# Normalised tokens turned by VectorE and DRAM, and all products of six terms made in parts, in a fused attention and feed-forward kernel

### What is the reference?

```python
def _layernorm(x, axis=-1, eps=1e-05):
    m = jnp.mean(x, axis=axis, keepdims=True)
    v = jnp.var(x, axis=axis, keepdims=True)
    return (x - m) / jnp.sqrt(v + eps)
# attention: 16 heads of 16, scale = 16 ** -0.5
qkv = x @ qkv_w + qkv_b
qkv = qkv.reshape(b, n, 3, H, D)
q, k, v = jnp.moveaxis(qkv, 2, 0)
attn = jnp.einsum('bnhd,bmhd->bhnm', q, k) * scale
attn = jax.nn.softmax(attn, axis=-1)
out = jnp.einsum('bhnm,bmhd->bnhd', attn, v).reshape(b, n, c)
out = out @ proj_w + proj_b
# feed-forward: the weights are w_int / 127
gate = jnp.einsum('bsd,hd->bsh', x, wg)
up = jnp.einsum('bsd,hd->bsh', x, wu)
h = jax.nn.silu(gate) * up
return jnp.einsum('bsh,dh->bsd', h, wd)
# together
xn = _layernorm(x, axis=-1)
x = x + attention(xn, qkv_w, qkv_b, proj_w, proj_b) + feed_forward(xn, w_gate, w_up, w_down)
```

### What does the change do?

- The schedule of a row: the transposes (xn) are gone from step 3, and the projection, q and k each take one step from 3 to 8; q 1 and k 1, which were made together in step 8, have a step each. The maxima's transposes move from slot 1 to slot 0, after the scores of that slot.
- The tokens: GpSimd writes the normalised tokens in blocks, VectorE transposes blocks of 32 by 32, four transfers write them to DRAM and one brings them back as channels by tokens (xn_wide), from where ScalarE and GpSimd split them in steps 2 and 3. The raw tokens are loaded by four transfers so that the blocks fall into place. The first row's tokens are still transposed by TensorE.
- Products: q 1, k 1 and both halves of the projection are made in parts as well. ScalarE takes one part and VectorE adds the other; for the projection GpSimd adds the part that ScalarE took to the residual. Of every such product ten twelfths come ahead of the transposed scores, one between them and the scores, and one behind the scores.
- Transfers: the high parts of q and k are written twice to DRAM, so that a stack of three parts is loaded by one transfer in place of two; SyncE's order and the steps of the statistics are laid anew.

```diff
-SPREADS = 2
-STACK_LOADS = 8
+SPREADS = 4
+STACK_LOADS = 4
 HIGH_AT = (0, 1)
+
+HIGHS_IN_DRAM = (slice(0, 3, 2), slice(1, 3))
+LOW_IN_DRAM = (1, 0)
...
-    (2, 0, "up", 5, 0, (1,)), (2, 0, "gate", 5, 0, (0,)), (2, 1, "max", 1, 0, (2,)),
-    (3, 0, "xn", 0, 1, (1,)), (3, 0, "xn", 1, 1, (2,)),
-    (4, 0, "proj", 0, -1, (0, 1)),
-    (5, 0, "q", 0, 1, (2, 1)),
-    (6, 0, "k", 0, 1, (0, 2)), (6, 1, "max", 2, 0, (1,)),
-    (7, 0, "proj", 1, -1, (0, 1)),
-    (8, 0, "q", 1, 1, (2,)), (8, 0, "k", 1, 1, (0,)),
-    (9, 0, "down", 0, 0, (1, 2)),
-    (10, 0, "down", 1, 0, (0, 1)), (10, 1, "max", 3, 0, (2,)),
+    (2, 0, "up", 5, 0, (1,)), (2, 0, "gate", 5, 0, (0,)), (2, 0, "max", 1, 0, (2,)),
+    (3, 0, "proj", 0, -1, (2, 1)),
+    (4, 0, "q", 0, 1, (0, 2)),
+    (5, 0, "k", 0, 1, (1, 0)),
+    (6, 0, "proj", 1, -1, (2, 1)), (6, 0, "max", 2, 0, (0,)),
+    (7, 0, "q", 1, 1, (2, 0)),
+    (8, 0, "k", 1, 1, (1, 2)),
+    (9, 0, "down", 0, 0, (0, 1)),
+    (10, 0, "down", 1, 0, (1, 2)), (10, 0, "max", 3, 0, (0,)),
     (11, 0, "up", 0, 1, (1,)), (11, 0, "gate", 0, 1, (0,)),
     (12, 0, "up", 1, 1, (2,)), (12, 0, "gate", 1, 1, (1,)),
     (13, 0, "up", 2, 1, (0,)), (13, 0, "gate", 2, 1, (2,)),
-    (14, 0, "up", 3, 1, (1,)), (14, 0, "gate", 3, 1, (0,)), (14, 1, "max", 0, 1, (2,)),
+    (14, 0, "up", 3, 1, (1,)), (14, 0, "gate", 3, 1, (0,)), (14, 0, "max", 0, 1, (2,)),
     (15, 0, "v", 0, 1, (2, 1)),
...
-ENDS = {"proj": (6, 0), "up": (0, 1)}
-
-PART_TERMS = 6
-
-TOGETHER = {("up", i): ("gate", i) for i in range(KH)} | {("q", 1): ("k", 1)}
-
-IN_PARTS = (("v", 0), ("v", 1), ("q", 0), ("k", 0))
+ENDS = {"up": (0, 1)}
+
+TWELFTHS = 12
+
+TOGETHER = {("up", i): ("gate", i) for i in range(KH)}
+
+IN_PARTS = tuple((kind, i) for kind in ("v", "q", "k", "proj") for i in range(2))
...
-STATS_AT = ((5, 1), (6, 1), (7, 1), (10, 1))
+STATS_AT = ((8, 1), (9, 1), (9, 2), (10, 1))
 AVERAGE_AT = (10, 2)
 
-RESID_AT = ((8, 0), (9, 2))
+RESID_AT = ((8, 0), (9, 0))
 
 ROW1_STATS_AT = ((4, 2), (5, 1), (5, 2), (6, 1))
 ROW1_AVERAGE_AT = (13, 2)
+
+
+TURN_AT = ((13, 1), (14, 1))
+ROW1_TURN_AT = ((0, 1), (0, 2))
+
+TOKENS_SPLIT_AT = ((2, 2), (3, 1))
...
+        xn_blocks = sb("xn_blocks", [P, C // 32, NT, 32])
+        xn_wide = xn_blocks[:, :, :, :].rearrange("p b t r -> p (b t r)").rearrange("p (k n) -> p k n", k=KC)
...
-                sp.dma_start(xn[:, :, :], x_rows[at]).then_inc(x_in, 16)
+                for q in range(NT):
+                    sp.dma_start(xn[32 * q:32 * (q + 1), :, :], x_blocks[at, q]).then_inc(x_in, 16)
+
+            def turn(at):
+
+                sp.wait_ge(turn_done, KC * at)
+                places = x_turned.rearrange("(b r) (q n) -> q r b n", r=32, q=NT)
+                for q in range(NT):
+                    sp.dma_start(places[q], xn[32 * q:32 * (q + 1), :, :].rearrange("p t c -> p (t c)").rearrange(
+                        "p (b n) -> p b n", n=P)).then_inc(turned_out, 16)
+                sp.wait_ge(turned_out, 16 * NT * at)
+                sp.dma_start(xn_wide, x_turned.rearrange("(k p) n -> p k n", p=P)).then_inc(turned_in, 16)
...
+                mine = to[P * i:P * (i + 1)]
+                if row.like == -1:
+                    sp.wait_ge(act_done, count(row, first_on_act, kind=kind, index=i))
+                else:
+                    sp.wait_ge(split_high, len(SPLITS) * row.at + SPLITS.index((kind, i)) + 1)
+                high = qk_parts[i][:, which, HIGH_AT[which], :].bitcast(F32)
+                sp.dma_start(mine[:, HIGHS_IN_DRAM[which]],
+                             high.unsqueeze(1).broadcast_to([P, 2, TOK])).then_inc(spread[i], 16)
                 if row.like == -1:
                     sp.wait_ge(dve_free, count(row, freed_by_dve, kind=kind, index=i))
                 else:
                     sp.wait_ge(split_low, len(SPLITS) * row.at + SPLITS.index((kind, i)) + 1)
-                sp.dma_start(to[P * i:P * (i + 1)], qk_parts[i][:, which, :, :].bitcast(F32)).then_inc(spread[i], 16)
+                sp.dma_start(mine[:, LOW_IN_DRAM[which]],
+                             qk_parts[i][:, which, 1 - HIGH_AT[which], :].bitcast(F32)).then_inc(spread[i], 16)
...
-                    for stack, parts, high in ((q_stack, q_spread, 0), (k_stack, k_spread, 1)):
+                    for stack, parts in ((q_stack, q_spread), (k_stack, k_spread)):
                         both = parts[P * (g // 2):P * (g // 2 + 1)].rearrange("(p r e d) a n -> r e (d a) p n", p=2, r=2,
                                                                              e=2)[:, g % 2]
                         first = HALF * half
-                        sp.dma_start(stack[first:first + 2 * HD, 2 * g:2 * g + 2].bitcast(F32),
+                        sp.dma_start(stack[first:first + STACK, 2 * g:2 * g + 2].bitcast(F32),
                                      both[half]).then_inc(stack_in[g], 16)
-                        sp.dma_start(stack[first + 2 * HD:first + STACK, 2 * g:2 * g + 2].bitcast(F32),
-                                     both[half, high::2]).then_inc(stack_in[g], 16)
...
+                if row.like == -1:
+
+                    sp.wait_ge(dense_done, count(row, any_chunk, kind="xn", index=1))
+                    load_x(1)
+                elif row.has(2):
+                    if row.like == 0:
+                        turn(1)
+                    load_x(row.at + 2)
...
-            def normalise(number):
+            def normalise(row, number):
                 pool.wait_ge(const_pool, 1)
                 pool.wait_ge(rstd_done, number + 1)
+                if row.like >= 0:
+
+                    pool.wait_ge(split_low, len(SPLITS) * row.at + SPLITS.index(("xn", 1)) + 1)
                 for t in range(NT):
-                    nc.gpsimd.tensor_scalar(xn[:, t, :], xn[:, t, :], moments[:, t, 0:1], rstd[:, t:t + 1],
+                    nc.gpsimd.tensor_scalar(xn_blocks[:, :, t, :], xn[:, t, :].rearrange("p (b r) -> p b r", r=32), moments[:, t, 0:1], rstd[:, t:t + 1],
...
+            def add_projection(row, chunk):
+
+                i = chunk[3]
+                pool.wait_ge(act_free, count(row, freed_by_act, chunk))
+                pool.wait_ge(dve_free, count(row, freed_by_dve, chunk))
+                both = resid[:, 2 * i:2 * i + 2, :]
+                nc.gpsimd.tensor_tensor(both, p_part[:, i, :].rearrange("p (t c) -> p t c", t=2), both, ALU.add
+                                        ).then_inc(projected, 1)
...
+                elif kind == "proj":
+                    if row.like > 1:
+
+                        act.wait_ge(projected, KC * (row.at - 2) + i + 1)
+                    nc.scalar.activation(halves(p_part[:, i, :]), bank, ACT.Copy).then_inc(act_free, 1)
...
-            def split_into_high(row, chunk, n):
-
-                _, _, kind, i, _, _ = chunk
-                wait_freed(act, row, chunk)
+            def split_into_high(row, item, n):
+
+                kind, i = item
                 if kind == "xn":
-                    high = xn_t[0][:, i, :]
+                    act.wait_ge(turned_in, 16 * (row.at + 1))
+
+                    act.wait_ge(dense_done, count(row, any_chunk, kind="gate", index=KH - 1))
+                    both, high = xn_wide[:, i, :], xn_t[0][:, i, :]
                 else:
+                    wait_freed(act, row, chunk_named(row.like, kind, i))
+                    both = whole[:, WHOLE_AT[kind, i], :]
                     which = 0 if kind == "q" else 1
                     high = qk_parts[i][:, which, HIGH_AT[which], :]
 
                     act.wait_ge(spread[i], 16 * SPREADS * (row.at + 1))
-                nc.scalar.activation(high, whole[:, WHOLE_AT[kind, i], :], ACT.Copy).then_inc(split_high, 1)
+                nc.scalar.activation(high, both, ACT.Copy).then_inc(split_high, 1)
...
+            def turn_blocks(half, number):
+                dve.wait_ge(xn_done, NT * (number + 1))
+                n = C // 64
+                nc.vector.transpose(xn[:, 2 * half:2 * half + 2, :].rearrange("p t c -> p (t c)"),
+                                    xn_blocks[:, n * half:n * (half + 1), :, :].rearrange("p b t r -> p (b t r)")
+                                    ).then_inc(turn_done, 1)
...
+                if kind == "proj":
+                    dve.wait_ge(dense_done, count(row, any_chunk, chunk))
+
+                    dve.wait_ge(dve_free, count(of_row(row, -1), freed_by_dve, kind="down", index=i))
+                    both = resid[:, 2 * i:2 * i + 2, :]
+                    nc.vector.tensor_tensor(both, part.rearrange("p (t c) -> p t c", t=2), both, ALU.add
+                                            ).then_inc(dve_free, 1)
+                    return
...
-            def product_in_parts(row, chunk, last):
+            def product_in_parts(row, chunk, part):
+
+
 
                 _, _, kind, i, _, _ = chunk
                 if kind == "v":
                     terms = [(h, a, b, k) for h in range(2) for a, b in SPLIT for k in range(KC)]
```

(110 more changed lines are left out.)

71 lines of the change are left out of this document (28 added, 43 removed).

### What does the profiler show before the change?

How to read it: one execution, slowest core, us unless ns; L and a number is a source line. 1 busy time by engine, 2 the same in 40 slices (tenths; PEclk the granted TensorE clock), 3 DMA queues, 4 the chain that set the end, 5 groups by cost and what they waited for, 6 DMA issues and landing times.

```text
span 598.5 us, 13746 instructions
## 1 busy us (share of the span) xinstructions
PE 573.7 (96%) x4844; PEld 336.0 (56%) x4844; DVE 453.7 (76%) x575; ACT 417.8 (70%) x572; POOL 285.9 (48%) x271
## 2 busy tenths in 40 slices
PE   7888999999999999999999999999999999998896
PEld 6555456554755556554665557565665557554443
DVE  5887777788678777888777887788778787788742
ACT  3745765887577866878667866788758876687563
POOL 3165436634465525744465534844367444253120
PEclk9999899999999999999999999999999999999999
DMA  8790165121922146222842138221661219320101
GB/s 277 234 148 12 36 171 151 45 66 66 252 57 55 54 146 155 53 53 83 190 133 52 38 110 206 54 54 54 169 160 33 48 55 227 93 55 20 55 2 37
DMA packets 38608, 59.18 MB, mean 99 GB/s; under 512 B 6320, under 2 KB 21680, under 8 KB 38576
## 3 DMA queue, kind: packets, MB, share of 16 engines
q1 hardware_dynamic: 38576, 58.75, 37.8%
HBM read 37.23 MB, written 20.97 MB: 97 GB/s over the span
## 4 chain that ended last, share of the span: by engine, by line
PE 84%; DVE 7%; DMA 3%; ACT 2%; issue 2%; SPq 1%; DVEq 0%; ACTq 0%
PE dense L1184 29%; PE o_bank L1158 19%; PE st_bank L1125 14%; PE s_bank L1142 11%; PE dense L1213 6%; DVE neg_max L909 5%; PE dense L1168 2%; PE dense L1276 1%; ACT probs L759 1%; DMA probs<-in_L_attn_qkv_w 1%; PE dense L1284 1%; DMA k_spread<-qk_parts 1%; DMA k_stack<-k_spread 1%; ACT raw_d L776 0%; PE st_bank L1142 0%
## 5 line engine op out<-in xcount | busy, mean ns | idle before, releaser
L909 DVE TENSOR_REDUCE neg_max<-s_bank 128x2 f32<-128x1024 f32 x250 | 305.2, 1221 | 75.0 <-PE s_bank L1142 73.0
L759 ACT ACTIVATE probs<-st_bank 128x1024 f32<-128x1024 f32 x250 | 256.6, 1026 | 111.3 <-PE st_bank L1125 108.7
L1158 PE MATMUL o_bank<-probs,v_ones 128*32 128x512 f32 x1024 | 136.8, 606 | 0.0
L1125 PE MATMUL st_bank<-q_stack,k_stack 50*128 50x512 f32 x500 | 118.3, 468 | 5.3 <-ACT probs L759 4.6
L1142 PE MATMUL s_bank<-k_stack,q_stack 48*128 48x512 f32 x500 | 107.0, 422 | 4.5 <-DVE neg_max L909 3.5
L1125 PEld LDWEIGHTS st_bank<-q_stack,k_stack 50*128 50x128 f32 x500 | 47.2, 184 | 110.3 <-ACT probs L759 68.0
L671 POOL TENSOR_TENSOR gated<-gated,hid 128x512 f32<-128x512 f32 x48 | 61.6, 1284 | 44.3 <-DVE gated L931 34.7
L677 POOL TENSOR_TENSOR hid_tl<-gated,hid_th 128x512 fp32r<-128x512 f32 x48 | 61.8, 1287 | 36.7 <-ACT hid_th L855 36.7
L1142 PEld LDWEIGHTS s_bank<-k_stack,q_stack 48*128 48x128 f32 x500 | 47.6, 185 | 27.4 <-DVE neg_max L909 20.7
L1184 PE MATMUL dense<-xn_tl,w_uh 64*128 64x512 f32 x176 | 61.9, 391 | 0.0
L1184 PE MATMUL dense<-xn_tl,w_gh 64*128 64x512 f32 x176 | 61.9, 391 | 0.0
(11 more groups left out here) (155 smaller groups left out, 842.4 us busy)
## 6 DMA issues: line engine op xcount, KB each, us to landing
q_spread<-qk_parts SPq DMA_DIRECT2D x16, 512.0 KB, 3.7
k_spread<-qk_parts SPq DMA_DIRECT2D x16, 512.0 KB, 3.7
q_stack<-q_spread SPq DMA_DIRECT2D x64, 128.0 KB, 3.1
k_stack<-k_spread SPq DMA_DIRECT2D x64, 128.0 KB, 3.3
q_stack<-q_spread SPq DMA_DIRECT2D x64, 64.0 KB, 3.2
k_stack<-k_spread SPq DMA_DIRECT2D x64, 64.0 KB, 3.3
resid<-in_L_attn_x SPq DMA_DIRECT2D x16, 256.0 KB, 3.7
out<-resid SPq DMA_DIRECT2D x15, 256.0 KB, 2.2
```

What stands on the lines that cost most here:

```text
L759: nc.scalar.activation(probs[:, s % 2, 2 * half:2 * half + 2, :], transposed_bank(row, s, half)[:, :, :], ACT.Exp, scale=SCALE).then_inc(e ...
L909: nc.vector.tensor_reduce(neg_max[:, g % 2, :, NT * pair + qt], score_bank(row, half)[:, :, :], AX_X, ALU.max, negate=True).then_inc(max_d ...
L1125: done = nc.tensor.matmul(transposed_bank(row, s, half)[:, r, :], k_stack[rows, pair, P * kt:P * (kt + 1)], q_stack[rows, pair, :], start= ...
L1158: done = nc.tensor.matmul(o_bank[32 * j:32 * (j + 1), :], v_ones[:, kt, 8 * (g // 2) + 2 * j + g % 2, :], probs[:, (s - 1) % 2, j, :], sta ...
```

### How fast was the old version?

| | before |
|---|---|
| median of 3 runs | 601.63 us (600.79 to 606.14) |
| the profiled execution | 600.41 us, span 598.5 us |
| TensorE matmul busy | 573.7 us (96%) |
| VectorE busy | 453.7 us (76%) |
| ScalarE busy | 417.8 us (70%) |
| GpSimd busy | 285.9 us (48%) |
| chain of waits | TensorE 84%, VectorE 7%, DMA 3%, ScalarE 2%, issue 2% |
| DMA queue 1 | 58.75 MB, 37.8% of 16 engines |
| granted TensorE clock | 0.997 of full speed |

### Faster or slower?

The kernel now needs 1.5% less time.

| | before | after |
|---|---|---|
| median | 602.18 us (600.79 to 606.14) | 593.28 us (591.02 to 594.56) |
| the profiled execution | 600.41 us, span 598.5 us | 593.17 us, span 591.3 us |
| TensorE matmul busy | 573.7 us | 561.3 us |
| VectorE busy | 453.7 us | 466.7 us |
| GpSimd busy | 285.9 us | 303.2 us |

The ratio is 0.9845, with a 95% interval of 0.9804 to 0.9885: 1.5% faster.

The account below looks back on a forecast made before the run. TensorE was taken to set the end (96% of the span busy, 84% of the chain of waits). Transposes, balance and row 0's delay gave 601.6 - 7.0 - 5 + 1.5 = 591 us, 8 in 10 between 582 and 601.

Parts of the forecast that it names:

- first step: Step 3 of a row: removing eight token transposes from TensorE saves 1.0 us in each of seven rows, 7.0 us.
- the transposes lay straight on the path: TensorE, seven rows prepared ahead: the eight token transposes, 1.0 us a row, come straight off the time, 7.0 us.
- The balance: Steps 3 to 8, one product each: about half of 1.4 us a row beyond the transposes, 0.7 x 7 = 5 us.
- The fear of VectorE: VectorE's added 2.8 us between dependent maxima, with token splits: 2.5 us new waits a row, about 612 us; slower 0.12.
- The delay of the turned tokens in row 0: Row 0, tokens through DRAM: two serial transfers of about 4 us, room about 8 us; 1 to 2 us lost once.

### Why was the prediction right in the time and wrong in its first step?

**The main cause.** The changed kernel took 593.28 us for 602.18, ratio 0.9845, where 591 us was predicted, with 582 to 601 as the range. The cause is a shorter row: where six steps held the transposes, four single products and one step with two, each of them now holds one product, made in parts. From one row to the next TensorE went from 69.06 to 66.62 us, and five rows of the loop gave 12.2 us. Steps 3 to 8 took 3.69, 4.19, 4.10, 3.97, 4.37 and 5.20 us before, 25.52 in all, and 3.61, 4.24, 3.65, 3.99, 3.60 and 3.66 after, 22.75 in all; the other ten steps lost 0.3 us net. By products: the step of the transposes and the step that q 1 and k 1 shared took 8.89 us, and q 1 and k 1 with a step each take 7.26, which is 1.6 us less; the two projection steps went from 8.56 to 7.60, 1.0 less; q 0 and k 0 give the other 0.2. These shares are read from the timelines and were not measured one by one. What runs show by themselves is that leaving out transposes alone gives nothing, and that the gain holds only as long as VectorE's additions stand where the maxima don't wait for them.

**That the transposes lay straight on the path (7 us) was wrong.** The prediction took their 1.0 us in the timeline as time that the row would lose with them. With six of the eight taken out of the kernel before and all else left, the time was 601.07 us, ratio 1.0 (0.9978 to 1.0022), and the step was 3.69 us as it had been. TensorE waited 0.47 us for ScalarE's exponentials in their place, and its next weight load waited for VectorE's maximum. A step has two exponentials of 1.03 us and the takes of a gate and an up product (0.59 and 0.60) on ScalarE, and two maxima of 1.22 us on VectorE, and it does not get below some 3.5 to 3.7 us with whatever little TensorE has in it. The trace of the kernel before had this in it: in its last row step 3 holds no transposes, and took the same 3.69 us, with TensorE waiting 0.88 us for the exponentials. The transposes stood in a gap. Their going is worth something only because a projection of six terms moved into the place, and because q 1 and k 1, together 5.20 us in one step, could so have a step each (3.60 and 3.66 us).

**The balance (0.7 us a row) was right in kind and too small.** Beyond the 1.0 us of the transposes the prediction gave the even steps half of the 1.4 us that it saw, for fear of VectorE; a row lost 2.4 us in all. It put all of that down to evenness. The projection products themselves also became shorter: made in parts, the same 24 matmuls take 1.5 us of TensorE's timeline for 1.8. In the last row, which has no transposes, no q and no k in either kernel and so nothing to spread, the two projection steps went from 8.57 to 7.68 us, as much as in the other rows. So this part of the gain is not the balance's, and no run made the projection in parts alone.

**The fear of VectorE was too large.** VectorE did get the 2.8 us a row, two turns of 0.69 and two additions of 0.68. They cost little: step 9 takes 5.18 us for 4.97. A detail of the change that the prediction did not weigh keeps it so: the additions stand behind the second maximum of a step. Put back behind the first one, the kernel took 598.88 us, ratio 0.9957, and a row 67.8 us, 1.2 more: in step 5 and step 9 an addition and a transposition of the output (0.69 and 0.70 us) then stood between two maxima, and TensorE waited 0.42 us for the second of these. With the last two twelfths of each product both behind the scores a row took 0.3 to 0.7 us more. That is a second, smaller part.

**The delay of the turned tokens in row 0 (1 to 2 us) was put too small.** The prediction let row 0 gain 1.7 us as the other rows and lose 1.5 by the delay. It took 70.89 us, 1.8 more than before and 4.3 more than a row of the loop. ScalarE waited 1.2 us for the turned tokens there, TensorE had no projection to fill the step with, since there is no row before, and then waited 1.30 us for ScalarE; behind that it had 0.51 of its clock from 71.5 to 75 us. In a kernel with the high parts of q and k written once ScalarE waited 0.8 us, the clock did not fall there, and row 0 took 68.04 us, 1.4 more than a row of the changed kernel's loop. So the delay by itself may well be of the forecast size; what came on top with the lower clock was not in the term.

**What the prediction left out** were the other transfers. The changed kernel moved 74.47 MB on its queue for 58.75. At the start the load of row 1's tokens stood ahead of the first q and k, whose high parts were written twice: the first stack landed late, TensorE idled for 2.96 us, had 0.58 of its clock for the next 4 us, and row 0 began 4.3 us later. With the tokens' load moved behind the first q and k the wait was gone and row 0 began at 55.39 us for 58.74; the kernel took 587.99 us, ratio 0.9817 (0.9747 to 0.9888), which is not clearly apart from 0.9845. In row 6 the store of half of the residual went to the queue behind the next row's stack loads, its reload had to wait for it, and a step took 7.52 us for 4.4. With the order of before for these two transfers it took 4.22 us and the kernel 585.62 us, ratio 0.9742 (0.9696 to 0.9788): below the 591 us that were forecast. In the profiled executions the two places off the loop cost 4.3 and 3.7 us; no run had both put right, and other executions of the same orders show that either figure can be some 2 to 3 us smaller.

**That the time came near the forecast is in part luck.** The forecast had 12 us of gain in the rows 0 to 6 and 1.5 us of loss. Measured were 12.2 us in the rows 1 to 5 and 2.2 in row 7, which the forecast had left as it was, against losses of 4.3 at the start, 1.8 in row 0 and 0.9 in row 6, of which it had only row 0's.

The Trainium skill, DMA: Bandwidth & Descriptors, section "Queues, rings and completion order", says that each DMA engine takes the descriptors of a ring in their order. By that rule the store waits for what was issued ahead of it; the trace agrees, with 5.5 us from issue to landing behind four loads of a stack against 2.1 us for the same store put ahead of them.

What stays open: why row 6 had the longest step. In row 5 the same reload was issued 428.55 - 423.49 = 5.1 us behind its store and GpSimd began with it 4.3 us later, and in row 6 it was 5.5 and 5.4 us. The margin in the loop was small, and these 1.5 us used it up, but what slowed the transfers there was not isolated. Also not isolated is how the gain divides between the even steps and the projection made in parts: only the 1.2 us of VectorE's order and the 0.3 to 0.7 us of the twelfths were measured by themselves. Of row 7's 2.2 us, 1.5 stand in steps 3 to 8; what gave the rest stays open.

### What carries over to other kernels?

An instruction group that sits on the busiest engine's timeline is not for that reason worth its length: look at whether the step it stands in has a floor from the other engines (here about 3.6 us of exponentials and maxima), if possible in an iteration that lacks the group, and count its removal only if other work can move into the place. An engine that gets more work need not slow a kernel, if the new work stands where no one waits for what comes behind it; the same additions one maximum earlier cost 1.2 us of 67. When a change adds traffic, follow the first and the last iterations and each store whose buffer is loaded again, as that is where the queue's order shows.

### What did the runs show of the hardware?

Idle stretches of TensorE cost more than their length here. Behind waits of 2.96 and 2.10 us the granted clock was 0.58 for 4 us and 0.66 for 5 us, where it had been 1.00, so that part of these stretches ran at 1.2 GHz in place of 2.4. The Trainium skill, TensorE: Matmul & The Clock Gate, section "HAM oscillation — how this bites in real kernels", tells of the same: a wait for a DMA lets the array fall back, and the work behind it starts slowly. The trace agrees with it for the wait of 2.96 us, which was one for a DMA. It does not happen behind every wait: where the first stack came after a wait of 1.97 us, the clock stayed at 1.00 from 30 to 60 us.

The clock also made the times scatter. Four profiled kernels whose start has the same order of work began row 0 at 56.15, 58.74, 61.07 and 62.04 us, with different shares of the clock between 30 and 60 us (1.00 throughout in the first; 0.93 and 0.56 from 40 to 60 us in the last). Two with the start of the kernel before began it at 54.44 and 57.48 us, the second with 0.69 of the clock from 40 to 50 us though no wait up to there was longer than 0.9 us. So a difference of 3 us between the starts of two executions is not by itself the work of a change; the distances between rows of the loop repeat much better.
